# TensorE multiplies ones by the identity where it waits in short phases; first uses and loads are moved and phases joined

### What does this kernel compute?

```python
x = x + _L0_attn_ref(_layernorm(x, axis=-1), ...)          # 16 heads, rotary, q and k normalized
x = x + _L0_xattn_ref(ctx_1024, _layernorm(x, axis=-1), ctx_1024, ...)   # relative position bias
x = x + _L0_ffn_ref(_layernorm(x, axis=-1), ...)           # 64 experts, 6 for a token, one shared
x = x + _L1_attn_ref(_layernorm(x, axis=-1), ...)
x = x + _L1_xattn_ref(_layernorm(x, axis=-1), ctx_1024, mask_Bx1x1xS2_ff0, ...)  # two attentions, LSTM, ffn
x = x + _L1_ffn_ref(_layernorm(x, axis=-1), ...)           # attention and 8 experts, 2 for a token
x = x + _L2_attn_ref(_layernorm(x, axis=-1), ...)
x = x + _L2_xattn_ref(_layernorm(x, axis=-1), ctx_1024, ...)
x = x + _L2_ffn_ref(_layernorm(x, axis=-1), ...)           # 16 experts and two shared
x = x + _L3_attn_ref(_layernorm(x, axis=-1), ...)          # gated delta rule, 8 heads, then an ffn
x = x + _L3_xattn_ref(_layernorm(x, axis=-1), ctx_1024, ...)
x = x + _L3_ffn_ref(_layernorm(x, axis=-1), ...)           # quantized swiglu
return x
```

### What was edited?

A helper `busy(pe, bank, n)` issues n products of a bf16 matrix of ones with the bf16 identity, 512 columns each, into a PSUM bank that nothing reads at that time. It is called in TensorE's list in the normalizations, the projections, `token_qk`, `attend`, `turn`, `route`, the gathered expert part and the second layer's self-attention, at places where TensorE would next wait for another engine. Two normalizations that follow each other become one phase (`normalize_twice`), in two parts of the kernel. GpSimd makes a small product at the start. The relation table and the DRAM tables are loaded in the first attention and no longer in a phase of their own before the second. In the first expert part the first weights are loaded during the routing, the shared expert's first product and curve move into the routing phase, and the phase after it is joined with the expert loop. The weights of the last layer's delta rule are loaded in the joined normalization. The phase that zeroes XR is dropped: the attention writes its bias row there. The functional diff, cut to its core:

```diff
+        first_sum = sb("first_sum", [P, 4])
...
+                pool.wait_ge(s["zeroed"], 3)
+                pool.memset(first_sum[:, :], 1.0).then_inc(s["zeroed"], 1)
+                pool.wait_ge(s["zeroed"], 4)
+                pool.tensor_tensor(first_sum[:, :], first_sum[:, :], first_sum[:, :], ALU.mult).then_inc(s["zeroed"], 1)
...
+        def load_relations(sp):
+            sp.dma_start(REL[:, :, :, :], d["rel"]).then_inc(rel_loaded, 16)
...
+            sp.wait_ge(rel_loaded, 16)
+            sp.wait_ge(rest_loaded, 128)
...
+        def busy(pe, bank, n):
+            for _ in range(n):
+                pe.matmul(PS[:, bank, :].rearrange("p (r k) -> p r k", r=4), onesb[:, :],
+                          identb[:, :].unsqueeze(1).broadcast_to([P, 4, P]), start=True, stop=True)
@@ normalize
                 def _(pe):
+                    busy(pe, 7, 6)
+                    if not counted:
+                        pe.wait_ge(s["stat"], TILES)
+                        busy(pe, 7, 5)
+                    pe.wait_ge(s["stat"], (1 if counted else 2) * TILES)
+                    busy(pe, 7, 3)
                     for t in range(TILES):
                         pe.wait_ge(s["normed"], t + 1)
...
+                    busy(pe, 7, 4)
...
+        def normalize_twice(src, mid, dst, dstT, eps, eps2, gain=None, shift=None, rms=False, load=None):
+            with phase("stat", "rooted", "stat2", "normed", "turned", "copied") as (block, s):
+                if load is not None:
+                    block.sync(load)
...
+                    for t in range(TILES):
+                        c.mark(dve.tensor_scalar(mid[:, t, :], src[:, t, :], mv[:, t, 0:1], rstd[:, t:t + 1],
+                                                 ALU.subtract, ALU.mult))
+                        if t > 0:
+                            dve.wait_ge(s["stat2"], 2 * t - 1)
+                            c.mark(dve.bn_stats(stats[:, t - 1, :], mid[:, t - 1, :]))
...
@@ normalize_and_project
                     some_values(0, 4)
+                    busy(pe, 0, 4)
...
                     some_values(8, BATCH)
+                    busy(pe, 0, 5)
@@ project
+                        pe.wait_ge(s["evac"], 1)
+                        busy(pe, 0, 5)
+                    else:
+                        busy(pe, 7, 4)
@@ token_qk
                     pe.wait_ge(s["vevac"], 4)
+                    pe.wait_ge(s["copied"], 1)
+                    if rotate_norm:
+                        pe.wait_ge(s["vec"], 12)
+                    busy(pe, 0, 14 if rotate_norm else 10)
                     pe.wait_ge(s["ready"], 1)
...
+                    busy(pe, 0, 6)
@@ attend
                         mm.then_inc(s["scored"], 1)
+                        if t == 0:
+                            busy(pe, 7, 8)
...
+                    busy(pe, 7, 5)
                     stages((scores, 0), (turn_out, 2), (turn_probs, 1), (project_out, 2), (mix, 1))
...
+                        if t == 2 and fresh:
+                            pool.tensor_copy(dst[:, :, :], bias_row.unsqueeze(1).broadcast_to([P, TILES, P]))\
+                                .then_inc(s["based"], 1)
@@ route
+                    if shared_up is not None:
+                        shared_up[0](pe, s["up"])
...
+                        busy(pe, 7, 10)
                         for i in range(2 + len(DIGITS)):
                             pe.wait_ge(s["tried"], i + 1)
...
                             mm.then_inc(s["summed"], 1)
+                            busy(pe, 7, 3)
@@ gathered experts
+                    if dense is None:
+                        pe.wait_ge(s["second"], 16 * TILES)
+                        busy(pe, 2, 9)
@@ l1_ffn
-            normalize(X, XR, HT, 1e-5)
-            normalize(XR, XN, HT, 1e-5, w("c_ln1_g"), w("c_ln1_b"))
+            normalize_twice(X, XR, XN, HT, 1e-5, 1e-5, w("c_ln1_g"), w("c_ln1_b"))
@@ second layer's self-attention
                     mm.then_inc(s["scored"], 1)
+                    busy(pe, 7, 8)
+                    pe.wait_ge(s["exped"], 1)
+                    busy(pe, 7, 8)
...
                     mm.then_inc(s["mixed"], 1)
+                    busy(pe, 7, 8)
@@ l0_ffn
-            route(HT, w("L0f_router"), 64, 6, "sigmoid", 48)
...
+            route(HT, w("L0f_router"), 64, 6, "sigmoid", 48, fetch_first, (shared_products, shared_curves))
-            with phase("turned", "copied", "stored", "loaded", "made", "shared", "opened") as (block, s):
...
-            with phase("loaded_even", "loaded_odd", "made", "hfree", "acted", "ready", "ymade",
-                       "copied", "turned", "added") as (block, s):
+            with phase("turned_gates", "copied_gates", "stored", "made", "acted", "ready", "ymade",
+                       "copied", "turned", "added") as (block, s):
...
@@ l1_xattn
-            with phase("zeroed") as (block, s):
-                @block.gpsimd
-                def _(pool):
-                    pool.memset(XR[:, :, :], 0.0).then_inc(s["zeroed"], 1)
...
-            attend(w("L1xs_o"), XR, "src", row("L1xs_o"), w("c_L1xs_bv"))
+            attend(w("L1xs_o"), XR, "src", row("L1xs_o"), w("c_L1xs_bv"), fresh=True)
@@ l3_attn
-            normalize(X, XR, HT, 1e-5)
-            normalize(XR, XN, HT, 1e-6, rms=True)
+            normalize_twice(X, XR, XN, HT, 1e-5, 1e-6, rms=True, load=load_delta)
@@ l0_attn
-            attend(w("L0a_o"), X, None, row("L0a_o"))
+            attend(w("L0a_o"), X, None, row("L0a_o"), load=load_relations)
@@ l0_xattn
-            with phase("rel") as (block, s):
...
-                    sp.dma_start(REL[:, :, :, :], d["rel"]).then_inc(s["rel"], 16)
...
-                    sp.wait_ge(s["rel"], 16)
```

More of the change, by code:

```diff
@@ L216, in decoder_kernel @@
         rest_loaded = nc.alloc_semaphore("rest_loaded")
+        rel_loaded = nc.alloc_semaphore("rel_loaded")
+        dense_loaded = [nc.alloc_semaphore(f"dense_loaded{i}") for i in range(2)]
         gate_loaded = [nc.alloc_semaphore(f"gate_loaded{i}") for i in range(4)]
@@ L262, in _, with norm_factors @@
                     pool.memset(VD[r * SEQ:(r + 1) * SEQ, :, :, r, HD:HD + 1], 1.0).then_inc(s["zeroed"], 1)
[L264 to L271, removed]
+                pool.wait_ge(s["zeroed"], 3)
[4 more added lines that the diff above has]
+            sp.dma_start(REL[:, :, :, :], d["rel"]).then_inc(rel_loaded, 16)
+            flat = lambda a: a.rearrange("(p r) f -> p (r f)", p=P)
+            for xs, ys, slots in ((xs1_dram, ys1_dram, d["slots1"]), (xs2_dram, ys2_dram, d["slots2"])):
+                sp.dma_start(flat(xs[2 * TOK:, :]), flat(slots)).then_inc(tables_ready, 16)
+                sp.dma_start(flat(ys[0:2 * TOK, :]), flat(d["nothing"])).then_inc(tables_ready, 16)
+            sp.wait_ge(rel_loaded, 16)
+            sp.wait_ge(rest_loaded, 128)
+        def norm_factors(dve, c, rooted, src, eps, rms, counted, root=1):
             if not counted:
@@ L285, in norm_factors @@
             c.step(dve.tensor_scalar(rstd[:, :], mv[:, :, 1], eps, None, ALU.add))
-            dve.wait_ge(rooted, 1)
+            dve.wait_ge(rooted, root)
             c.step(dve.reciprocal(rstd[:, :], rstd[:, :]))
+        def busy(pe, bank, n):
+            for _ in range(n):
+                pe.matmul(PS[:, bank, :].rearrange("p (r k) -> p r k", r=4), onesb[:, :],
+                          identb[:, :].unsqueeze(1).broadcast_to([P, 4, P]), start=True, stop=True)
         def normalize(src, dst, dstT, eps, gain=None, shift=None, rms=False, counted=False, beside=None):
@@ L316, in _ @@
                     act.wait_ge(s["stat"], (1 if counted else 2) * TILES + (4 if rms else 1))
+                    act.activation(rstd[:, :], rstd[:, :], ACT.Sqrt).then_inc(s["rooted"], 1)
+                    for h in range(2):
+                        act.wait_ge(s["turned"], 4 * h + 4)
+                        o = dstT[:, h * HALF:(h + 1) * HALF]
+                        if gain is None:
+                            act.activation(o, PS[:, h, :], ACT.Copy).then_inc(s["copied"], 1)
+                        else:
+                            act.activation(o, PS[:, h, :], ACT.Identity, bias=shift, scale=gain)\
+                               .then_inc(s["copied"], 1)
@@ new lines, in _ @@
+                    act.wait_ge(s["copied"], 2)
+        def normalize_twice(src, mid, dst, dstT, eps, eps2, gain=None, shift=None, rms=False, load=None):
+            with phase("stat", "rooted", "stat2", "normed", "turned", "copied") as (block, s):
+                if load is not None:
+                    block.sync(load)
+                @block.vector
+                def _(dve):
+                    norm_factors(dve, Chain(dve, s["stat"]), s["rooted"], src, eps, False, False)
+                    c = Chain(dve, s["stat2"])
+                    for t in range(TILES):
[4 more added lines that the diff above has]
+                            c.mark(dve.bn_stats(stats[:, t - 1, :], mid[:, t - 1, :]))
+                    c.join()
```

(112 more changed lines are left out.)

### What does the profiler show before the change?

How to read it: one execution, slowest core, us unless ns; L and a number is a source line. 1 busy time by engine, 2 the same in 40 slices (tenths; PEclk the granted TensorE clock), 3 DMA queues, 4 the chain that set the end, 5 groups by cost and what they waited for, 6 DMA issues and landing times. The chain is left out here.

```text
span 1585.8 us, 31819 instructions
## 1 busy us (share of the span) xinstructions
PE 1126.9 (71%) x13217; PEld 794.2 (50%) x13217; DVE 803.2 (51%) x2069; ACT 553.1 (35%) x946; POOL 282.4 (18%) x268
## 2 busy tenths in 40 slices
PE   3378599887978776667175836927888898886852
PEld 2255444355655444456164623915666676774521
DVE  4565333445545544336224755435656555563757
ACT  2244332234334222335032511215444434443541
POOL 0202000021120000020430203514322333320200
PEclk8597699968578899868585857957999999998975
DMA  4002276300000000000410023230000000000000
GB/s 190 1 27 103 63 189 192 93 1 1 1 1 2 2 2 2 0 1 21 154 53 1 2 90 113 62 102 2 2 2 2 2 2 2 2 2 0 2 1 13
DMA packets 31263, 59.75 MB, mean 38 GB/s; under 512 B 4456, under 2 KB 19432, under 8 KB 30768
## 3 DMA queue, kind: packets, MB, share of 16 engines
q1 hardware_dynamic: 25872, 46.52, 10.0%
q10 hardware_dynamic: 2688, 6.70, 1.1%
q0 software_dynamic: 2560, 4.49, 0.9%
HBM read 52.42 MB, written 9.77 MB: 39 GB/s over the span
## 5 line engine op out<-in xcount | busy, mean ns | idle before, releaser
L580 POOL TENSOR_TENSOR BIG<-KT,CS 128x512 f32<-128x512 f32 x64 | 64.4, 1036 | 548.7 <-SPq L166 424.0
L668 DVE TENSOR_REDUCE BIG<-PS 128x16 f32<-128x1024 f32 x64 | 78.3, 1224 | 102.3 <-PE PS L618 101.0
L714 ACT ACTIVATE BIG<-BIG 128x1024 f32<-128x1024 f32 x64 | 67.6, 1056 | 71.1 <-DVE BIG L669 70.4
L642 PE MATMUL PS<-VD,BIG 128*64 128x18 f32 x2048 | 82.3, 225 | 8.4 <-ACT BIG L708 8.0
L642 PEld LDWEIGHTS PS<-VD,BIG 128*64 128x64 f32 x2048 | 77.1, 156 | 20.5 <-issue 17.6
L629 PE MATMUL PS<-CS,BIG 128*128 128x128 f32 x512 | 84.1, 319 | 0.0
L708 ACT ACTIVATE BIG<-PS 128x512 f32<-128x512 f32 x128 | 71.4, 595 | 36.5 <-PE PS L629 35.1
L1419 DVE TENSOR_TENSOR BIG<-BIG 128x1024 f32<-128x1024 f32 x32 | 39.2, 1225 | 83.3 <-ACT BIG L1411 83.3
L669 DVE TENSOR_TENSOR BIG<-PS,BIG 128x1024 f32<-128x1024 f32 x64 | 78.3, 1224 | 2.2
L618 PE MATMUL PS<-BIG,QT 32*64 32x256 f32 x1024 | 57.5, 508 | 25.1 <-POOL BIG L580 16.9
L629 PEld LDWEIGHTS PS<-CS,BIG 128*128 128x128 f32 x512 | 71.7, 167 | 6.9 <-issue 3.8
(11 more groups left out here) (428 smaller groups left out, 2533.2 us busy)
## 6 DMA issues: line engine op xcount, KB each, us to landing
BIG<-gates_dram SPq DMA_DIRECT2D x64, 256.0 KB, 4.2
BIG<-L2f_w_dram SPq DMA_DIRECT2D x48, 128.0 KB, 3.3
WT<-weights_dram ACTq DMA_DIRECT2D x1, 4685.5 KB
BIG<-L0f_w_dram SPq DMA_DIRECT2D x16, 256.0 KB, 3.3
BIG<-L1f_w_dram SPq DMA_DIRECT2D x16, 256.0 KB, 5.6
BIG<-L3a_w_dram SPq DMA_DIRECT2D x1, 2048.0 KB, 7.9
xs_dram<-slots_dram SPq DMA_DIRECT2D x1, 1300.0 KB, 13.4
EXTRA<-xs_dram SPq DMA_DIRECT2D x15, 81.2 KB, 2.1
```

What stands on the lines that cost most here:

```text
L580: pool.tensor_tensor(KM[t], KT[:, t * P:(t + 1) * P].unsqueeze(1).broadcast_to([P, GROUPS, P]), cst("gmask").unsqueeze(2).broadcast_to([P, ...
L642: mm = pe.matmul(mixed[q, 2 * j:2 * j + 2, :], PT[t % 2][:, j, q], VD[:, PER * t + b, j, :, :], start=True, stop=True)
L668: c.step(dve.tensor_reduce(m, S, AX.X, ALU.max))
L714: act.activation(EX[t % 3], EX[t % 3], ACT.Exp).then_inc(s["exped"], 1)
```

### How long did it take before?

| what | value |
|---|---|
| time before, median of 3 runs | 1583.83 us (1569.98 to 1586.58) |
| the profiled execution | 1587.7 us, span 1585.8 us |
| mean granted TensorE clock | 0.809 |
| TensorE matmuls, busy | 1126.9 us (71%) |
| VectorE, busy | 803.2 us (51%) |
| ScalarE, busy | 553.1 us (35%) |
| GpSimd, busy | 282.4 us (18%) |
| DMA, mean over the span | 38 GB/s |

### What was expected?

It took TensorE's clock and a few waits without arithmetic as the bound. Terms of 40 + 12 + 8 + 6 + 5 + 8 + 2 - 5 = 76 us gave 1507 us, between 1460 and 1550.

### What happened to the run time?

Change in run time: -4.5%.

The kernel after takes 1503.57 us (median of four runs, 1501.09 to 1509.55); the kernel before, run beside it, 1576.9 us (1564.54 to 1586.58). The ratio is 0.9545, with a 95% interval of 0.9461 to 0.9628. The profiled execution of after has a span of 1501.3 us, and the mean granted clock is 0.909, where it was 0.809. Executions more than 1.5% above the fastest one of the same kernel are left out of the ratios; of the kernel before that is one, of 1588.48 us.

A forecast was written before the change was run, and what follows sets the result against it.

The forecast's parts named there:

- come to the attentions warm: At the attentions' starts: full-width products in TensorE's idle places bring it there at the full clock, recovering 40 us.
- the fourth attention loses 20 us: In the fourth attention: eight steps at the low clock, each about 2.5 us longer, cost about 20 us.
- the other seven lose 40 us in sixteen cold steps: In the other seven attentions: some sixteen low-clock steps, mostly their first two, cost about 40 us.
- 12 us for projections, transposes and routing: In projections, transposes and routing: running at the low clock was estimated to cost another 12 us.
- 5 us for dummies in the way: In TensorE's queue: dummies still queued when their real input comes cost perhaps 5 us in all.
- 29 us for the moved work: Over the whole kernel: moved loads, early first use, joined phases and the dropped phase give 29 us.
- the joined normalizations: At the two pairs of normalizations that follow each other: joining each pair gives 8 us.
- the early product: At the kernel's start: a small GpSimd product takes away about 8 us of waiting before GpSimd's first product.
- the relation table moved: In the attention before: loading the relation table there gives about 5 us.
- the first experts' phase: At the first expert part: asking for weights during the routing and joining the two phases gives about 6 us.
- the zeroing phase dropped: At the phase that zeroes XR: dropping it gives 2 us.
- The way to the other side: In every phase: clock stays at 0.50, dummies delay real products, 1600 us; slower by over 1% was given 0.03.

### Why was the prediction right in its sum and wrong in its terms?

The change takes the kernel from 1576.9 to 1503.57 us, 73 us, and the main cause is TensorE's clock, whose mean went from 0.809 to 0.909 between the two profiled executions: the same kernel with only the products of ones by the identity (the dummies) left out took 1548.82 us, 45 us more, and the old kernel with only these products added took 1524.72 us, 46 us less than the 1571.06 us beside it. The moved loads, first uses and joined phases give another 22 us: 1571.06 to 1548.82 us. (45 and 22 us are 6 short of 73, since the median of the old kernel differs by 6 us between the two sets of runs.) The forecast was 76 us and 1507 us. Its large terms were each off, and the errors cancel: that the sum came out so near was luck.

- **That TensorE, kept busy in the phases ahead, should come to the attentions warm (at the full clock), for 40 us.** This step failed, in mechanism and in size. With the dummies everywhere but in the attentions, these took 307.1 us, the same as the 307.2 us with no dummies at all; with the dummies in the attentions alone, 285.5 us. In the old kernel's trace six of the eight attentions do begin at 0.50, but coming warm did not help: with dummies everywhere but in the attentions TensorE came to all eight at a granted clock of 1.00; in the third, for one, it then had only the first tile's scores to do, waited 2.74 us for VectorE, and was at 0.50 for the next tiles. Eight of the thirteen dummies of each attention stand behind the first tile's scores and fill this hole of a starting pipeline; five stand ahead of the scores, and what each group does without the other was not tried. All dummies together are worth 22 us over the eight attentions (307.2 to 285.1 us).
- **That the fourth attention loses 20 us, since all its eight steps (one tile's turn of the pipeline each) are cold, and the other seven lose 40 us in sixteen cold steps of 2.5 us.** For the fourth that was nearly true of the profiled execution, where it was 16.2 us longer than in the kernel after, and not of the kernel: in a second trace of the old kernel the clock rose within the second step, and the attention took 39.0 instead of 53.6 us. A count of cold steps from one trace counted luck. For the other seven the price was too high: together they were 21.3 us longer than in the kernel after, since two of their steps lost the full 2.5 us and the other slow ones 0.2 to 1.9 us.
- **12 us for projections, transposes and routing, less 5 us for dummies in the way: 7 us net.** The term was too small. Outside the attentions the dummies give 24.5 us net (1240.7 to 1216.2 us, with the dummies left out and with them). 6.0 us of it lie between the seventh and the eighth attention, 5.8 between the fifth and the sixth, 5.1 between the sixth and the seventh, 3.6 ahead of the first. Short matmuls in many phases went faster there: the transposes of the normalizations from 454 to 318 ns each, those of `token_qk` from 412 to 276 ns. The forecast priced most of the low clock in the attentions; as much of the gain lay outside them.
- **29 us for the moved work.** Measured 22 us. The sizes held but for two, the joined normalizations and the early product. Term by term, from the stages of the kernel without dummies beside those of before: the relation table moved, 6.0 us (5 forecast); the first experts' phase, with the attention's set-up behind it, 5.3 us (6); the zeroing phase dropped, 2.1 us (2); the stages with the two joined normalizations, 1.9 and 3.7 us, with the load moved into one of them (8); the early GpSimd product, 2.0 to 3.2 us (8). The two traces of before differ by up to 1.6 us in one stage, so each of these is good to about that.
- **8 us for the early product.** It was read as idle time taken away, and it was time moved. GpSimd's first product has a start-up in both places: it began 8.3 us after the keys were written before, and 10.20 us after GpSimd was done with its other work at the kernel's start after. There it holds the end of the first phase, and the first statistics start at 14.40 instead of 9.35 us. So 5.05 us of the 8.3 is given back at once.
- **The way to the other side: that the clock might not rise and the dummies stand in front of real products (1600 us).** It did not come about with all dummies in place. It did in small with dummies in the fourth attention alone: eight ran at the low clock for 3.59 us and made that attention's first step 0.7 us longer, and no gain was measured in all (ratio 0.999, 0.9947 to 1.0033).

The Trainium skill, "TensorE: Matmul & The Clock Gate", section "What's actually happening", says that the number of matmuls that run slow differs from one execution of a kernel to the next; the two traces of before agree, 53.6 and 39.0 us for the same attention. The same section of the Trainium skill puts the cost of this ramp at under 1% of a typical kernel's span. Here the clock fell anew in one attention after the other, the dummies are worth 45 us of 1548.82, 2.9%, and the measurement decides.

### What carries over to other kernels?

In this kernel TensorE's clock was lost where a pipeline starts and TensorE waits for the first item to come round. Filler products (dummies) inside that start kept it, with the attentions at 285.5 us; fillers in the phases before alone did nothing for it (307.1 against 307.2 us), though they gave 22 us in those phases themselves. Fillers cost nothing as long as they end before the real input comes. The eight behind the first scores did so at the full clock, with 0.86 to 0.90 us to spare, and not at the low one, where they delayed a step by 0.7 us. That was in one traced execution in which they did not keep the clock; why is open. A start-up cost that is moved is saved only where the engines wait at least as long for something else; here 5.05 of 8.3 us came back as a longer first phase. And cold steps should be counted in more than one trace.

### What did the runs show of the hardware?

TensorE could stay at the low clock through a whole attention though it counted as busy nearly all the time: 35.41 of 40 us busy at a granted clock of 0.53 in one execution, and 32.14 us at 0.88 in another of the same kernel, with 364 and 521 matmuls done. In the kernel after, the steps of one attention are all the same to 0.1 us (3.95 us in all steps of the third). The spread between executions was 25 us in the kernel before (1562 to 1587), 8 us in the kernel after (1501.09 to 1509.55) and 3 us with the dummies of the attentions only (1523.32 to 1526.38). But it was 7 us with no dummies at all (1546.65 to 1553.33) and 11 us with dummies only outside the attentions (1522.66 to 1534.05), four executions each, so that the dummies narrow it is not shown. Nor is the clock fixed by the few us before: in two kernels TensorE did the same for 7.7 us up to the fourth attention's first scores, to 0.01 us, and then had a granted clock of 0.50 in one and 1.00 in the other.

GpSimd's first product took 10.20 us to begin at the kernel's start, against 7.4 us from the reading of its configuration (56.8 us) to its start (64.20 us) in the kernel before. Over all traces it was 9.82 to 11.15 us at the start, in four, and 6.8 to 7.4 us in mid kernel, in four. The Trainium skill, "GPSIMD Engine Reference", section "2.1 Instruction dispatch", gives about 6 us for the first call to newly loaded code; all these traces show more. That the weights' loads at the kernel's start make it longer was not tried.
